# A recurrent stack's prologue: per-batch products back to back, gate weights in two transfers, update projections behind the first reset product

## The diff under test

In the prologue the filler between the three per-batch products goes behind them, and the filler behind the transpose is cut from two to one. The transfer of the gate weights and U matrices becomes two, each with a semaphore of its own. VectorE adds the biases to the per-batch products ahead of the last operation of the layer norm instead of after it. The three update-gate projections of chunk 0 move behind the first reset product, which now waits for two of the three scaled U matrices, not for all. The router's two per-batch products move from the first slot of the first step to the second, which has two fillers instead of three.

```diff
@@ -103,8 +103,8 @@
         ps_a, ps_b, ps_c = bank("ps_a"), bank("ps_b"), bank("ps_c")
 
 
-        s_cond_w, s_gru, s_cond, s_moe, s_ada, s_const, s_h30 = (
-            sem(n) for n in ("cond_weights_loaded", "gru_loaded", "cond_loaded", "moe_loaded",
+        s_cond_w, s_gru, s_gru_u, s_cond, s_moe, s_ada, s_const, s_h30 = (
+            sem(n) for n in ("cond_weights_loaded", "gate_weights_loaded", "u_weights_loaded", "cond_loaded", "moe_loaded",
                              "ada_loaded", "const_loaded", "rnn_start_loaded"))
         s_w2 = [sem(f"w2_loaded{m}") for m in range(4)]
         x_loaded = [sem(f"x_loaded{p}") for p in range(2)]
@@ -185,7 +185,7 @@
 
 
 
-        WARM = {0: ((0, 3), (2, 4), (1, 2), (1, 2), (1, 2), (0, 2), (0, 2), (1, 3)),
+        WARM = {0: ((0, 2), (2, 4), (1, 2), (1, 2), (1, 2), (0, 2), (0, 2), (1, 3)),
                 1: ((0, 3), (0, 2), (1, 2), (0, 1), (0, 1), (0, 1), (0, 0), (0, 0))}
         GATE_STEPS = 14
         SPREAD = 2.0 ** 100
@@ -223,7 +223,8 @@
         def _(sp):
             sp.dma_start(gru[:, 0:G_W], gru_pack[:, 0:G_W]).then_inc(s_cond_w, 16)
             sp.dma_start(xin[0][:, :], x_t[:, 0:CB]).then_inc(x_loaded[0], 16)
-            sp.dma_start(gru[:, G_W:G_END], gru_pack[:, G_W:G_END]).then_inc(s_gru, 16)
+            sp.dma_start(gru[:, G_W:G_U], gru_pack[:, G_W:G_U]).then_inc(s_gru, 16)
+            sp.dma_start(gru[:, G_U:G_END], gru_pack[:, G_U:G_END]).then_inc(s_gru_u, 16)
             sp.dma_start(xin[1][:, :], x_t[:, CB:2 * CB]).then_inc(x_loaded[1], 16)
             sp.dma_start(rnn[1][:, cols(ST - 1)], gru_pack[:, 0:B]).then_inc(s_h30, 16)
             sp.dma_start(ada[:, :], ada_pack).then_inc(s_ada, 16)
@@ -283,7 +284,7 @@
             pool.tensor_tensor(lnstat[:, 4:5], lnstat[:, 3:4], lnstat[:, 5:6], ALU.pow).then_inc(ln_pow, 1)
 
             low_x_first()
-            pool.wait_ge(s_gru, 16)
+            pool.wait_ge(s_gru_u, 16)
             pool.tensor_scalar(u_scaled[:, 0:2 * D], gru[:, G_U:G_U + 2 * D], 0.5, None, ALU.mult).then_inc(u_ready, 1)
             pool.tensor_scalar(u_scaled[:, 2 * D:3 * D], gru[:, G_U + 2 * D:G_END], 0.25, None,
                                ALU.mult).then_inc(u_ready, 1)
@@ -345,15 +346,13 @@
             for n in range(3):
                 last = mm(ps_b[:, n * B:(n + 1) * B], gru[:, G_C + n * 128:G_C + (n + 1) * 128],
                           gru[:, G_COND:G_COND + B], start=(n == 0), stop=True, skip_group_check=True)
-                if n < 2:
-                    keep_warm(1)
             last.then_inc(v_mm, 1)
-            keep_warm(1)
+            keep_warm(3)
 
             pe.wait_ge(ln_dve, LN_OUT)
             pe.wait_ge(s_const, 16)
             nc.tensor.transpose(ps_c[:, 0:B], lnbuf[:, 2, :], ident[0:B, 0:B]).then_inc(ln_tp, 1)
-            keep_warm(2)
+            keep_warm(1)
 
             def router_terms():
 
@@ -432,10 +431,9 @@
 
                 if c in WARM:
                     keep_warm(WARM[c][s][slot])
-                if (c, s, slot) == (0, 0, 0):
+                if (c, s, slot) == (0, 0, 1):
+
                     router_terms()
-                if (c, s, slot) == (0, 0, 1):
-
                     pe.wait_ge(c_ready, 1)
                     mm(ps_c[:, 0:B], ada[:, A_W1:A_W1 + D], adah[:, 0, :], start=True, stop=True).then_inc(h2_mm, 1)
                 if c in ADAPTER_MM:
@@ -656,10 +654,8 @@
             pe.wait_ge(gate_lo_ready, 1)
             project_r(-1, 1)
             project_h(1)
-            project_z(-1, 1)
             project_low_r(-1, 1)
             project_low_h(1)
-            project_low_z(1)
 
             def iteration(h, p):
                 c = 2 * h + p
@@ -668,14 +664,19 @@
                     if has(c, 0):
                         if isinstance(c, int) and c * ST + s == 0:
                             pe.wait_ge(h_zero, 1)
-                            pe.wait_ge(u_ready, 2)
+                            pe.wait_ge(u_ready, 1)
                         need(pe, h_ready, c * ST + s)
                         mm(ps_rh[p][:, cols(s)], gate_u(0), before, start=False, stop=True,
                            skip_group_check=True).then_inc(r_mm, 1)
+                        if isinstance(c, int) and c * ST + s == 0:
+                            project_z(-1, 1)
+                            project_low_z(1)
                         mm(ps_z[p][:, cols(s)], gate_u(1), before, start=False, stop=True,
                            skip_group_check=True).then_inc(z_mm, 1)
                     slot_a(h, p, c, s)
                     if has(c, 0):
+                        if isinstance(c, int) and c * ST + s == 0:
+                            pe.wait_ge(u_ready, 2)
                         pe.wait_ge(rh_ready, c * ST + s + 1)
                         mm(ps_rh[p][:, CB + s * B:CB + (s + 1) * B], gate_u(2), rh[:, :], start=False, stop=True,
                            skip_group_check=True).then_inc(c_mm, 1)
@@ -982,15 +983,15 @@
             ln(v.reduce_sum(lnstat[:, 2:3], lnbuf[:, 1, :], axis=AX.X))
             ln(v.tensor_scalar(lnstat[:, 3:4], lnstat[:, 2:3], 1.0 / D, LN_EPS, ALU.mult, ALU.add))
             assert ln_count[0] == LN_VAR
+            dve.wait_ge(v_mm, 1)
+            v.tensor_tensor(vterm[:, :, :], ps_b[:, 0:3 * B].rearrange("p (n b) -> p n b", b=B),
+                            gru[:, G_B:G_B + 3].unsqueeze(2).broadcast_to([128, 3, B]), ALU.add).then_inc(v_ready, 1)
             dve.wait_ge(ln_pow, 1)
             ln(v.tensor_scalar(lnbuf[:, 2, :], lnbuf[:, 0, :], lnstat[:, 4:5], None, ALU.mult))
             assert ln_count[0] == LN_OUT
 
 
 
-            dve.wait_ge(v_mm, 1)
-            v.tensor_tensor(vterm[:, :, :], ps_b[:, 0:3 * B].rearrange("p (n b) -> p n b", b=B),
-                            gru[:, G_B:G_B + 3].unsqueeze(2).broadcast_to([128, 3, B]), ALU.add).then_inc(v_ready, 1)
             dve.wait_ge(gate_hi_ready, 1)
             v.tensor_tensor(gate_lo[:, :], gru[:, G_W:G_U], gate_hi[:, :].bitcast(f32),
                             ALU.subtract).then_inc(gate_lo_ready, 1)
```

## The program it belongs to

```python
# 1. gated recurrence; cond is one vector per sequence
z = sigmoid(x_t @ W_z + h @ U_z + cond @ C_z + b_z)
r = sigmoid(x_t @ W_r + h @ U_r + cond @ C_r + b_r)
hh = tanh(x_t @ W + (r * h) @ U + cond @ C + b)
h = (1 - z) * h + z * hh                       # starts at 0
# 2. shared gated expert plus 2 of 8 routed experts; router: sigmoid(x @ router_w.T + cond @ router_t_w.T)
# 3. low-rank adapter whose factors are made per sequence:
c = layernorm(cond) * gamma + beta
w = gelu(c @ W1 + bias1) @ W2 + bias2          # a1, b1, a2, b2
# 4. plain recurrence: h = tanh(x_t @ Wx + b + h @ Wh), starts at cond
```

## The kernel as it stood

| what | value |
|---|---|
| time, median of 3 runs | 320.42 us (319.32 to 324.62) |
| the profiled execution: time, span | 319.6 us, 317.6 us |
| TensorE busy | 310.9 us, 98% of the span |
| VectorE, ScalarE, GpSimd busy | 68%, 51%, 8% |
| chain that ended last | TensorE 94%, transfers 2%, VectorE 2%, ScalarE 1% |
| granted TensorE clock | 1.00 in every stretch |

### Profiler output for the unedited kernel

How to read it: one execution, slowest core, us unless ns; L and a number is a source line. 1 busy time by engine, 2 the same in 40 slices (tenths; PEclk the granted TensorE clock), 3 DMA queues, 4 the chain that set the end, 5 groups by cost and what they waited for, 6 DMA issues and landing times.

```text
span 317.6 us, 7485 instructions
## 1 busy us (share of the span) xinstructions
PE 310.9 (98%) x2312; PEld 286.5 (90%) x2312; DVE 216.1 (68%) x954; ACT 161.4 (51%) x680; POOL 25.7 (8%) x43
## 2 busy tenths in 40 slices
PE   8999999999999999999999999999999999998986
PEld 4798988999999999999999999999999999997973
DVE  3357677777777777777777777777777777776520
ACT  4444345555556465555546564655555464453321
POOL 4000000000010100001010101000010101000111
PEclk9999999999999999999999999999999999999999
DMA  7700020202021020303030110303030201102101
GB/s 239 319 3 18 4 83 2 84 3 85 3 67 38 19 84 3 100 0 101 0 86 15 46 55 6 96 2 99 0 101 0 82 19 35 52 5 83 52 18 35
DMA packets 17299, 17.00 MB, mean 54 GB/s; under 512 B 4064, under 2 KB 16256, under 8 KB 17280
## 3 DMA queue, kind: packets, MB, share of 16 engines
q1 hardware_dynamic: 17088, 16.64, 16.9%
q10 hardware_dynamic: 192, 0.12, 0.2%
HBM read 14.40 MB, written 2.36 MB: 53 GB/s over the span
## 4 chain that ended last, share of the span: by engine, by line
PE 94%; DMA 2%; DVE 2%; SPq 1%; ACT 1%; issue 0%; POOL 0%; DVEq 0%; POOLq 0%
PE ps_z L675 9%; PE ps_a L522 9%; PE ps_n L583 8%; PE ps_rh L680 7%; PE ps_rh L673 7%; PE ps_b L366 6%; PE ps_c L366 5%; PE ps_a L465 5%; PE ps_a L527 5%; PE ps_a L484 4%; PE ps_n L333 3%; PE ps_rh L366 3%; PE ps_n L587 3%; PE ps_b L373 3%; PE ps_c L373 2%; PE ps_c L496 2%
## 5 line engine op out<-in xcount | busy, mean ns | idle before, releaser
L904 ACT ACTIVATE rgate<-ps_rh 128x32 f32<-128x32 f32 x128 | 25.2, 197 | 68.6 <-PE ps_rh L673 68.5
L910 ACT ACTIVATE cand<-ps_rh 128x32 f32<-128x32 f32 x128 | 25.2, 197 | 50.1 <-PE ps_rh L680 50.1
L1212 DVE SCALAR_TENSOR_TENSOR rh<-rgate,hist 128x32 f32<-128x32 f32 x128 | 24.7, 193 | 37.1 <-ACT rgate L904 34.8
L675 PE MATMUL ps_z<-hist,u_scaled 128*128 128x32 f32 x256 | 49.6, 276 | 0.0
L583 PE MATMUL ps_n<-rnn,ada 128*128 128x32 f32 x256 | 47.5, 268 | 0.6 <-ACT rnn L897 0.6
L673 PEld LDWEIGHTS ps_rh<-hist,u_scaled 128*128 128x128 f32 x256 | 42.7, 189 | 4.7 <-DVE hist L1225 1.1
L680 PEld LDWEIGHTS ps_rh<-rh,u_scaled 128*128 128x128 f32 x256 | 38.3, 188 | 6.7 <-DVE rh L1212 5.6
L583 PEld LDWEIGHTS ps_n<-rnn,ada 128*128 128x128 f32 x256 | 40.3, 191 | 4.4 <-ACT rnn L897 3.3
L680 PE MATMUL ps_rh<-rh,u_scaled 128*128 128x32 f32 x256 | 43.9, 254 | 0.0
L1221 DVE SCALAR_TENSOR_TENSOR take<-zgate,cand 128x32 f32<-128x32 f32 x128 | 24.2, 189 | 27.5 <-ACT cand L910 27.5
L673 PE MATMUL ps_rh<-hist,u_scaled 128*128 128x32 f32 x256 | 41.4, 244 | 0.0
(11 more groups left out here) (172 smaller groups left out, 644.9 us busy)
## 6 DMA issues: line engine op xcount, KB each, us to landing
gates_wide<-gate_rows_scratch SPq DMA_DIRECT2D x62, 128.0 KB, 3.0
xin<-x_t_dram SPq DMA_DIRECT2D x16, 128.0 KB, 2.4
w<-w_pack_dram SPq DMA_DIRECT2D x4, 512.0 KB, 7.4
out_dram<-yout SPq DMA_DIRECT2D x15, 128.0 KB, 2.5
moe<-moe_pack_dram SPq DMA_DIRECT2D x1, 908.0 KB, 10.3
gru<-gru_pack_dram SPq DMA_DIRECT2D x1, 384.0 KB, 3.8
ada<-ada_pack_dram SPq DMA_DIRECT2D x1, 337.5 KB, 3.9
gru<-gru_pack_dram SPq DMA_DIRECT2D x1, 262.0 KB, 2.7
```

What stands on the lines that cost most here:

```text
L675: mm(ps_z[p][:, cols(s)], gate_u(1), before, start=False, stop=True, skip_group_check=True).then_inc(z_mm, 1)
L904: fn(rgate[:, :], ps_rh[p][:, cols(s)], ACT.Tanh, scale=0.5).then_inc(r_ready, 1)
L910: fn(cand[:, :], ps_rh[p][:, CB + s * B:CB + (s + 1) * B], ACT.Tanh).then_inc(cand_ready, 1)
L1212: v.scalar_tensor_tensor(rh[:, :], rgate[:, :], 1.0, before, ALU.add, ALU.mult).then_inc(rh_ready, 1)
```

## A guess before measuring

The prediction took the prologue's chain of waits up to TensorE's projections, then TensorE itself, to bound the kernel. It summed 0.2 + 0.36 - 0.2 to about 0.4 us of 320.42 and predicted 319.9 us, range 318.4 to 321.8.

## On the chip

Run time stayed within half a per cent, down by 0.43%.

The changed kernel took 318.52 us (median of 7 runs, 318.12 to 319.31) against 320.42 us: a ratio of 0.9957, 95% interval 0.9937 to 0.9977, or some 1.4 us. The profiled execution took 318.22 us with a span of 316.2 us, 1.4 us less than before.

The account below looks back on a forecast made before the run.

Parts of the forecast that it names:

- What the prologue saves is passed on, but nothing later gets shorter.: After the first ten of 317.6 us: TensorE, nearly always busy with 94% of the chain of waits, only passes the saving on.
- The remainder of the gate weights: Prologue, VectorE: with half the gate transfer awaited and the per-batch term moved ahead, it starts about 0.2 us sooner than 6.29.
- Three projections behind the first reset product: Prologue, TensorE: three of nine projections, at 0.12 us each, go behind the first reset product, 0.36 us off the path.
- The router's products in the second slot: First step, second slot: router products (0.43 us) come in, one filler (0.21 us) goes; the slot ends about 0.2 us later.
- One more transfer issue: Prologue transfers: one more issue moves the later loads back by some 0.4 us, which the first step mostly hides.
- within 2%: Whole kernel time: the outcome that the change ends within 2% of the time before, given a chance of 0.93.
- The way to end slower, with TensorE at its lower rate until 16 us: Early TensorE: less filler doubles some 9 us of work, about 329 us; slower by over 2% had chance 0.04.

## Afterwards

### Why the prediction was right in its range and wrong in its reason

The main cause of the measured gain is an instruction fetch that no longer collides with a transfer, 278 us behind the edited code. The changed kernel's span is 1.4 us shorter, and 1.3 us of that lies after the last state of the gated recurrence (30.7 us before, 29.4 us after). There VectorE had waited 1.52 us for gate rows, because a 16 KB fetch for TensorE held one transfer engine for 1.72 us while they moved: 31 of 32 shares of the last two transfers landed in time, the last one 1.22 us after the fetch ended. The change makes TensorE's program three instructions shorter, and the fetch came 0.84 us later, when about half of those shares were in, and held up none.

- *"What the prologue saves is passed on, but nothing later gets shorter."* This is the step that failed. With the prologue untouched and two fillers fewer in the second chunk, the kernel took 0.9971 of the time before (0.9949 to 0.9993), with 29.4 us after the last state. With the whole change except that its two fillers were put back, the ratio was 1.0000 (0.9977 to 1.0022) and the stretch 30.5 us. In the kernel before with a hundred idle instructions more, the fetch came ahead of the transfers and the stretch was 29.4 us again, so it is the overlap that costs, not the length.
- *The remainder of the gate weights (VectorE's subtraction, on which the projections wait) would start 0.2 us sooner.* In the two profiles it started 0.37 us later (6.66 for 6.29 us). ScalarE's rounding started 0.10 us sooner, but VectorE's last layer-norm operation, which comes between, took 1.10 us where it had taken 0.66. One profile of each does not judge this term, though. In a kernel with the prologue untouched, two fillers fewer in the second chunk, the same operation took 1.48 us and the remainder started at 7.31 us; with the whole change except that its two fillers were put back, it took 0.63 us and the remainder started at 6.33 us. What stretches it was not tested.
- *Three projections behind the first reset product, 0.36 us off the path.* The size was right: from the first projection to the first reset product took 1.17 us before (7.12 to 8.29) and 0.82 us after (7.27 to 8.09).
- *The router's products in the second slot, 0.2 us given back.* The lead of the first state, 0.14 us, shrank to 0.04 us at the second: 0.10 us, half of the estimate. So in these two profiles the prologue gave 0.04 us by the second state, where the sum had 0.4.
- *One more transfer issue moves the later loads back by 0.4 us, mostly hidden.* They were issued 0.46 to 0.56 us later, and VectorE's wait for the adapter weights grew only from 0.26 to 0.34 us.
- *The range of 318.4 to 321.8 us* held 318.52 us near its lower end, and "within 2%" was right; but that was luck: the term that filled it was not in the sum. The forecast of 319.9 us had 0.5 us of gain (the terms as added, 0.2 + 0.36 - 0.2, give 0.36 us, or 320.1), the measured ratio 1.4 us.
- *The way to end slower, with TensorE at its lower rate until 16 us*, was not met by the change: in its profile a filler came every 0.21 us from 4.89 us on, where before the one at 5.91 us still took 0.43 us. Other executions, of kernels with and without the change, did run at the lower rate for longer (below).

The Trainium skill, "Runtime: NRT & Kernel Launch", section "Instruction fetch mechanics", says that each engine's program streams through a small memory in blocks of 16 KiB, 256 instructions, over a transfer queue of its own, and that crossing a block is mostly hidden. TensorE's blocks agree with the trace (16 KB each, 254 matmuls and weight loads between two), and so does "mostly hidden" for TensorE itself, which was busy for 17.34 of the 17.90 us between two fetches. The section says nothing of a transfer beside the fetch, which here was 1.4 us late. The skill's "DMA: Bandwidth & Descriptors", section "Queues, rings and completion order", says that an engine takes turns between queues by whole packets and that a transfer is split over up to 16 engines. The trace agrees in that 31 of 32 shares landed in time and one only 1.2 us after the fetch's packet had ended.

Some things stay open. Three instructions are about 0.2 us of TensorE's program (254 in the 17.9 us between two fetches), while the fetch moved by 0.84 us, and kernels of equal length had it at +2.04 and +2.51 us after the last state. Length places the fetch only to some half microsecond; each kernel has one profile, so how much it strays from execution to execution was not measured. One whole time fits badly: the changed kernel with three idle instructions more, as long as the kernel before, had the wait in its profile (1.62 us) and yet took 0.9967 of the time before (0.9934 to 1.0001). And the parts of the change were not run one by one: the changed kernel's 0.9957 and the 0.9971 with the prologue untouched have overlapping intervals, so what the new order gives or costs in the median is not shown.

### What to carry to other kernels

When a time moves and the edited stretch did not, align the two traces by a step that both have and look for the place where the distance changes; here it was one wait at the far end. Any edit that changes the number of an engine's instructions also moves its later fetches, so a gain or loss of half a per cent on a long program may belong to a fetch that met a transfer; add a few idle instructions to tell it apart from the edit, and compare the stretch where the wait stood, not only the whole time. A transfer that is waited for at once, split over sixteen engines, is only as early as the share whose engine has something else to do.

### What the runs showed of the hardware that was not expected

A block of instructions, one packet of 16 KB, took 1.72 us on one transfer engine among other transfers, and 0.88 to 1.51 us elsewhere in these profiles. Met while they moved, it made the last of four transfers 1.4 us late (4.5 us for 3.1). In all four kernels where that happened, the late share landed 1.19 to 1.23 us after the fetch had ended. In one kernel (fifty idle instructions more) a fetch fell among the issues of the four instead, and these took 3.56 us in place of 2.56.

TensorE can stay at its lower rate for 60 us and more. In the one execution with two hundred waits in the prologue, 353.73 us long, TensorE was busy for only 1.75 of the 4 us from 4 to 8 us, and its filler products ran at the lower rate until 63.7 us at least; the hundred instructions that the waits make take 0.05 us each in the trace. That the waits brought it about is not shown: one execution of the kernel before took 351.64 us, and one with the prologue untouched and two fillers fewer in the second chunk 355.49 us. The view of the filler's line (durations in ns min/median/max, first and last start in us), where ps_n are the fillers of the start and ps_a those of the end:

```profile
L333 PE MATMUL ps_n<-filler x44: 607/614/634, 3.2 to 63.7; 128*128 128x512 bf16 x44
...
L333 PE MATMUL ps_a<-filler x14: 379/380/380, 343.9 to 348.3; 128*128 128x512 bf16 x14
```

The granted clock of the profile reads 1.00 throughout that run (the trace's first record of it stands at 85 us), so it does not show this level; the spacing of the fillers in the chains does, 0.43 us at 1.2 GHz and 0.21 us at 2.4 GHz for 512 columns.

Even an untouched prologue varies, and not by the clock alone. With two fillers left out in the second chunk alone, the first state came at 11.04 us instead of 10.01, seven times the 0.14 us by which the new order of the prologue moved it. The fillers there reached the higher rate sooner than before, but VectorE's last layer-norm operation took 1.48 us instead of 0.66. The timeline of the kernel before:

```profile
5.42 0.66 DVE L986 TENSOR_SCALAR lnbuf<-lnbuf,lnstat 32x128 f32<-32x128 f32 x1 [0.76 <-POOL lnstat L283]
...
5.72 0.61 PE L333 MATMUL ps_n<-filler 128*128 128x512 bf16 x1
```

and of the kernel with two fillers fewer in the second chunk:

```profile
5.62 1.48 DVE L986 TENSOR_SCALAR lnbuf<-lnbuf,lnstat 32x128 f32<-32x128 f32 x1 [0.76 <-POOL lnstat L283]
5.73 0.39 PE L333 MATMUL ps_n<-filler 128*128 128x512 bf16 x1
```
